# One block for all phases, and the inverse norm by power on GpSimd

## The diff under test

All four kinds of phase write functions that give one step of each engine, and one list orders the steps of all phases on every engine, in one block. No engine drains between phases, and no semaphore is cleared before the end; counts run on over both layers. Buffers that one phase takes over from another are guarded by waits on the earlier phase's semaphores. The hardware loops of three kinds of phase are unrolled. The order of the steps interleaves the end of each phase with the start of the next.

```diff
+def run(window, mlstm, causal, ffn):
+    for i in range(8):
+        window(i)
+    for i in range(2):
+        window(8 + i)
+        mlstm(i)
+    window(10)
+    window(11)
+    for i in range(2, 8):
+        mlstm(i)
+    mlstm(8)
+    causal(0, 0)
+    mlstm(9)
+    causal(0, 1)
+    mlstm(10)
+    causal(0, 2)
+    causal(0, 3)
+    mlstm(11)
+    causal(0, 4)
+    causal(0, 5)
+    mlstm(12)
+    for layer in range(DEPTH):
+        for i in range(6 if layer == 0 else 3, 32):
+            causal(layer, i)
+        for i in range(3):
+            causal(layer, 32 + i)
+            if i < 2:
+                ffn(layer, i)
+        causal(layer, 35)
+        ffn(layer, 2)
+        causal(layer, 36)
+        for i in range(3, 8):
+            ffn(layer, i)
+        for i in range(3):
+            ffn(layer, 8 + i)
+            if layer + 1 < DEPTH:
+                causal(layer + 1, i)
```

PSUM's eight banks are allocated once and shared by all phases. In causal attention, the inverse norm moves:

```diff
 # ScalarE
-                if live(i, 1, N):
-                    g = i - 1
-                    act.wait_ge(s_ssc, g + 1)
-                    act.activation(lss[:], ssc[:], ACT.Ln).then_inc(s_lss, 1)
-                    act.wait_ge(s_lss, g + 1)
-                    wait(act, s_rot, g)
-                    act.activation(inv[:], lss[:], ACT.Exp, scale=-0.5).then_inc(s_inv, 1)
 # GpSimd, after the two rsum of the tile
+                pool.wait_ge(s_ssc, G + 1)
+                pool.tensor_tensor(inv[:], ssc[:], c("eps")[:, 3:4].broadcast_to([P, 2 * LH]),
+                                   ALU.pow).then_inc(s_inv, 1)
                 pool.wait_ge(s_rsum, 2 * (G + 1))
                 pool.wait_ge(s_inv, G + 1)
                 wait(pool, s_rturned, 2 * G)
                 pool.tensor_tensor(rot[:], rsum[:], inv[:].unsqueeze(2).broadcast_to([P, 2 * LH, LHD]),
                                    ALU.mult).then_inc(s_rot, 1)
```

More of the change, by code:

```diff
@@ L11 @@
+from collections import namedtuple
 from contextlib import ExitStack
@@ L62 @@
 NSMALL = _at
-def ahead(n):
-    return not isinstance(n, int) or n > 0
 def wait(eng, sem, n):
-    if ahead(n):
+    if n > 0:
         eng.wait_ge(sem, n)
 def live(i, lag, n):
[L78 to L90, removed]
+    return 0 <= i - lag < n
 def group_rows(x, g):
-    return x[:, bass.ds(g * GT, GT), :]
-LAYER_INPUTS = ("wqkv", "lwo", "qks", "w1", "w2", "ffncols", "b2")
+    return x[:, g * GT:(g + 1) * GT, :]
+LAYER_INPUTS = ("lwo", "qks", "w2", "ffncols", "b2")
 class Semaphores:
@@ L113, in clear, with split_weights @@
         self.nc.all_engine_barrier()
[L116 to L125, removed]
+Phase = namedtuple("Phase", ("tensor", "scalar", "vector", "gpsimd", "sync"))
+XPARTS = ((0, 1), (1, 2), (2, 4), (4, 8))
+def split_weights(pool, t, name, layer):
+    w, hi, lo, done = t[name], t[f"{name}_hi"][layer], t[f"{name}_lo"][layer], t["split"][name, layer]
+    pool.tensor_copy(hi[:], w[:]).then_inc(t["s_split"], 1)
+    pool.wait_ge(t["s_split"], done - 1)
+    pool.tensor_tensor(lo[:], w[:], hi[:].bitcast(F32), ALU.subtract).then_inc(t["s_split"], 1)
 class Norm:
@@ L147, in norm_stats @@
     dve.wait_ge(nm.s_stats, (g + 1) * GT)
-    apart(dve, nm.s_apart)
     for j in range(GT):
@@ new lines, in gated_ffn, with sync, step, tensor @@
+def gated_ffn(t, dram, sb, ps, sem):
+    X, Y, c, k = t["X"], t["Y"], t["c"], t["causal"]
+    H2 = D // 2
+    NCH = len(HCH)
+    x_in = sb("f_x_in", [P, 2, GT, D])
+    stats, meanvar = sb("f_stats", [P, GT, 6]), sb("f_meanvar", [P, 2, GT, 2])
+    vareps, rstd = sb("f_vareps", [P, GT]), sb("f_rstd", [P, GT])
+    h = sb("f_h", [P, GT, D])
+    hT = sb("f_hT", [P, GN])
+    h_hi, h_lo = sb("f_h_hi", [P, 2, GN], F32R), sb("f_h_lo", [P, 2, GN], F32R)
+    gelu = sb("f_gelu", [P, 2, GN])
+    gated = sb("f_gated", [P, 2, NCH, GN])
+    for name, n in (("wqkv", 3 * INNER), ("w1", 2 * HID)):
+        for part in ("hi", "lo"):
+            t[f"{name}_{part}"].append(sb(f"{name}_{part}1", [P, n], F32R))
+    ps_shift = ps["Q"][:, 0, :].rearrange("p (j x) -> p j x", x=P)
+    ps_turn, ps_out = ps["Q"][:, 1, :], ps["R"][:, 1, :].rearrange("p (j d) -> p j d", d=D)
+    ps_a, ps_g = (ps["T"], ps["S"]), (ps["R"][:, 0, :], ps["Q"][:, 2, :])
+    s_shift, s_in, s_stats, s_meanvar, s_rstd = (sem(f"f_{n}") for n in ("shifted", "x_in_ready", "stats_done",
+                                                                  "meanvar_done", "rstd_ready"))
+    s_h, s_turned, s_hT, s_hhi, s_hlo = (sem(f"f_{n}") for n in ("h_ready", "h_turned", "hT_ready", "h_hi_ready",
+                                                          "h_lo_ready"))
+    s_a, s_g, s_gelu, s_gated, s_out, s_bias, s_bias2, s_res = (
+        sem(f"f_{n}") for n in ("a_done", "g_done", "gelu_ready", "gated_ready", "out_done", "bias_added", "x_added",
+                         "residual_done"))
+    s_store, s_vareps = sem("f_stored"), sem("f_variance_ready")
+    N = GROUPS
+    def sync(sp):
+        def step(layer, i):
+            if layer == 0 and i == 0:
+                sp.wait_ge(t["s_split"], t["split"]["w1", 0])
+                for name in ("wqkv", "w1"):
+                    sp.dma_start(t[name][:], dram[f"{name}1"]).then_inc(t["s_raw"], 16)
+            if layer == DEPTH - 1 and live(i, 3, N):
+                g = i - 3
+                sp.wait_ge(s_res, layer * N + g + 1)
+                dst = dram["out"].rearrange("(t p) f -> p t f", p=P)
+                sp.dma_start(dst[:, g * GT:(g + 1) * GT, :], group_rows(Y, g)).then_inc(s_store, 16)
+                if g == N - 1:
+                    sp.wait_ge(s_store, 16 * N)
+        return step
+    def tensor(pe):
+        def hidden(layer, G, par, chunks):
+            w_hi, w_lo = t["w1_hi"][layer], t["w1_lo"][layer]
+            for n in chunks:
+                m, b = HCH[n], (NCH * par + n) % 2
+                for bank, at, done, used in ((ps_g, HID, s_g, s_gelu), (ps_a, 0, s_a, s_gated)):
+                    wait(pe, used, NCH * G + n - 1)
+                    part = slice(at + n * P, at + n * P + m)
+                    out = bank[b][0:m, :]
+                    pe.matmul(out, w_hi[:, part], h_hi[:, par, :], start=True, stop=False)
+                    pe.matmul(out, w_hi[:, part], h_lo[:, par, :], start=False, stop=False)
+                    pe.matmul(out, w_lo[:, part], h_hi[:, par, :], start=False, stop=True).then_inc(done, 1)
+        def step(layer, i):
+            base, par = layer * N, i % 2
+            if live(i, 2, N):
+                if i == 2:
+                    pe.wait_ge(t["s_split"], t["split"]["w1", layer])
+                    pe.wait_ge(k["qkT"], 2 * TILES * (layer + 1))
+                    pe.wait_ge(k["sub"], TILES * (layer + 1))
+                    pe.wait_ge(k["pT"], TILES * (layer + 1))
+                pe.wait_ge(s_hlo, (base + i) - 1)
+                hidden(layer, base + i - 2, par, (0,))
+            if live(i, 3, N):
+                g = i - 3
+                G = base + g
+                w2 = t["w2"][layer]
+                if g == 0:
+                    pe.wait_ge(k["res"], TILES * (layer + 1))
+                pe.wait_ge(s_gated, NCH * (G + 1))
+                wait(pe, s_res, G)
+                for j in range(GT):
+                    for n, m in enumerate(HCH):
+                        mm = pe.matmul(ps_out[:, j, :], gated[0:m, 1 - par, n, j * P:(j + 1) * P], w2[0:m, n, :],
+                                       start=(n == 0), stop=(n == NCH - 1))
+                mm.then_inc(s_out, 1)
+            if live(i, 0, N):
+                if i == 0:
+                    pe.wait_ge(k["rcos"], 2 * TILES * (layer + 1))
+                    pe.wait_ge(k["rsin"], 2 * TILES * (layer + 1))
+                pe.wait_ge(k["res"], TILES * layer + GT * (i + 1))
+                wait(pe, s_in, 2 * (base + i))
+                pe.matmul(ps_shift[:, :, H2:D], c("shift"), Y[:, i * GT:(i + 1) * GT, H2:D],
+                          start=True, stop=True).then_inc(s_shift, 1)
+            if live(i, 1, N):
+                g = i - 1
+                G = base + g
+                pe.wait_ge(s_h, GT * (G + 1))
+                wait(pe, s_hT, G)
+                for j in range(GT):
+                    mm = pe.transpose(ps_turn[:, j * P:(j + 1) * P], h[:, j, :], c("ident"))
+                mm.then_inc(s_turned, 1)
+            if live(i, 2, N):
+                hidden(layer, base + i - 2, par, (1,))
+            if live(i, 2, N):
+                hidden(layer, base + i - 2, par, (2,))
+        return step
+    def scalar(act):
+        def gelus(layer, G, par, chunks):
+            cols = t["ffncols"][layer]
+            for n in chunks:
+                m, b = HCH[n], (NCH * par + n) % 2
+                act.wait_ge(s_g, NCH * G + n + 1)
+                wait(act, s_gated, NCH * G + n - 1)
+                act.activation(gelu[0:m, b, :], ps_g[b][0:m, :], ACT.Gelu,
+                               bias=cols[0:m, 3 + n:4 + n]).then_inc(s_gelu, 1)
+        def step(layer, i):
+            base, par = layer * N, i % 2
+            if i == 2:
```

(171 more changed lines are left out.)

2138 lines of the change are left out of this document (991 added, 1147 removed).

## The computation

```python
x = x + attention_window_5(layernorm(x))            # 16 heads of 8, softmax over 5 neighbours
x = x + mlstm(layernorm(x), ctx, ctx)               # 4 heads of 32, gates, per-head RMS norm
x = x + ffn(layernorm(x))

# ffn, for l in range(2):
h = shift_token(x)                                  # half of the columns come from the token before
q, k, v = split(h @ wqkv[l])                        # 8 heads of 64
q = q / clip(norm(q), 1e-12) * q_scale[l]
k = k / clip(norm(k), 1e-12) * k_scale[l]
q, k = rotary_xpos(q, k)
x = x + local_causal_attention(q, k, v) @ wo[l]
h = layernorm(shift_token(x))
a, g = split(h @ w1[l] + b1[l])
x = x + (a * gelu(g)) @ w2[l] + b2[l]
```

## Baseline

| what | value |
|---|---|
| median of 3 runs | 964.65 us (962.04 to 968.63) |
| the profiled execution, its own time | 966.47 us |
| its span | 964.7 us |
| busy share of the span: PE, DVE, POOL, ACT | 84%, 75%, 58%, 51% |
| window attention | 0 to 160.6 us |
| mLSTM | 160.6 to 301 us |
| causal attention, first layer | 301 to 552 us |
| one tile of it in the steady state | 7.22 us |
| gated FFN, first layer | 552 to 633 us |
| causal attention, second layer | 633 to 885 us |
| gated FFN, second layer | 885 to 964.7 us |

### Profiler output for the unedited kernel

One profiled execution on the slowest core, in us unless ns is written; L12 is line 12 of the kernel. 1 busy time (PEld: TensorE's weight loads), 2 busy tenths in 40 slices (PEclk: granted clock), 3 DMA queues, 4 the chain that ended last, 5 costly groups with the idle time before them and its releaser, 6 DMA issues. The chain is left out here.

```text
span 964.7 us, 22501 instructions
## 1 busy us (share of the span) xinstructions
PE 811.0 (84%) x8216; PEld 608.0 (63%) x8288; DVE 727.4 (75%) x1606; ACT 494.0 (51%) x1158; POOL 559.3 (58%) x417
## 2 busy tenths in 40 slices
PE   3788874877763899999999589868999999986997
PEld 1344432655542677788787468757788788774786
DVE  4588864478765888888888277769888888882885
ACT  3334301546634666666666334336666666653442
POOL 4286754345642777677677332337777777772442
PEclk8899975677766999999999879999999999996899
DMA  9000001011000000000000000000000000000011
GB/s 287 0 1 0 1 0 54 22 46 44 13 1 1 2 2 2 2 2 2 2 2 2 2 0 1 1 1 1 3 2 3 2 2 2 3 2 1 15 30 45
DMA packets 16758, 14.59 MB, mean 15 GB/s; under 512 B 1088, under 2 KB 14528, under 8 KB 16656
## 3 DMA queue, kind: packets, MB, share of 16 engines
q1 hardware_dynamic: 15984, 12.34, 4.1%
q10 hardware_dynamic: 672, 0.88, 0.3%
HBM read 11.12 MB, written 2.10 MB: 14 GB/s over the span
## 5 line engine op out<-in xcount | busy, mean ns | idle before, releaser
L1189 POOL TENSOR_TENSOR c_rot<-c_rsum,c_inv 128x1024 f32<-128x1024 f32 x64 | 121.8, 1903 | 112.9 <-ACT c_inv L1099 108.0
L1182 POOL TENSOR_TENSOR c_rsum<-c_rcos,c_rsin 128x512 f32<-128x512 f32 x128 | 160.6, 1275 | 37.0 <-DVE c_rsin L1137 36.4
L1136 DVE TENSOR_TENSOR c_rcos<-c_ps_qk,c_costab 128x512 f32<-128x512 f32 x128 | 87.9, 687 | 9.6 <-ACT c_sq L1057 9.6
L1126 DVE TENSOR_REDUCE c_ssum<-c_prob 128x8 f32<-128x512 f32 x64 | 43.9, 686 | 59.1 <-ACT c_prob L1092 59.1
L1137 DVE TENSOR_TENSOR c_rsin<-c_ps_qk,c_sintab 128x512 f32<-128x512 f32 x128 | 87.2, 681 | 0.0
L997 PE MATMUL c_ps_score<-c_qkT 64*64 64x64 f32 x2048 | 74.2, 222 | 11.6 <-issue 10.1
L1007 PE MATMUL c_ps_o<-lwo,c_oT 128*128 128x128 f32 x512 | 76.0, 293 | 3.1 <-ACT c_oT L1085 3.1
L1160 DVE TENSOR_REDUCE c_ss<-c_sq 128x16 f32<-128x1024 f32 x64 | 77.4, 1209 | 0.0
L1173 POOL TENSOR_TENSOR c_pnorm<-c_prob,c_sinv 128x512 f32<-128x512 f32 x64 | 66.7, 1043 | 18.2 <-DVE c_sinv L1129 18.2
L1067 ACT ACTIVATE c_x_hi<-c_ps_o 128x128 fp32r<-128x128 f32 x64 | 17.8, 277 | 114.7 <-PE c_ps_o L1013 114.7
L997 PEld LDWEIGHTS c_ps_score<-c_qkT 64*64 64x64 f32 x2048 | 65.4, 136 | 14.8 <-issue 14.8
(11 more groups left out here) (196 smaller groups left out, 2127.1 us busy)
## 6 DMA issues: line engine op xcount, KB each, us to landing
X<-in_x SPq DMA_DIRECT2D x8, 256.0 KB, 7.6
b_ctxT<-in_ctxT SPq DMA_DIRECT2D x8, 256.0 KB, 3.1
b_ctx<-in_ctx SPq DMA_DIRECT2D x8, 256.0 KB, 2.9
out<-Y SPq DMA_DIRECT2D x8, 256.0 KB, 2.3
wqkv<-in_wqkv SPq DMA_DIRECT2D x2, 768.0 KB, 7.0
w<-in_w SPq DMA_DIRECT2D x2, 341.0 KB, 7.9
lwo<-in_lwo SPq DMA_DIRECT2D x2, 256.0 KB, 7.6
const<-in_const SPq DMA_DIRECT2D x1, 480.0 KB, 4.8
```

The costliest lines, as they stand in the source:

```text
L1136: dve.tensor_tensor(rcos[:, heads], qk[:, heads], costab[:, heads], ALU.mult).then_inc(s_rcos, 1)
L1182: pool.tensor_tensor(rsum[:, heads], rcos[:, heads], rsin[:, heads], ALU.add).then_inc(s_rsum, 1)
L1189: pool.tensor_tensor(rot[:], rsum[:], inv[:].unsqueeze(2).broadcast_to([P, 2 * LH, LHD]), ALU.mult).then_inc(s_rot, 1)
```

## Measured

Change in run time: +5.7%.

The changed kernel takes 1018.97 us, the median of 4 runs (1017.99 to 1020.88); the kernel before took 963.35 us beside it (961.63 to 968.63). The ratio is 1.057, with a 95% interval of 1.0523 to 1.0617: the change makes the kernel 5.7% slower. The mean granted clock of TensorE is 0.901 in the profiled execution, against 0.899 before, so nothing points to the clock as a cause.

What follows compares the result with a forecast made beforehand. Causal attention, 64 tiles at 7.22 us, was taken as bound by TensorE's nearly full queue and an equally long loop through GpSimd; 964.65 - 60 (block) + 13 (power) = 918 us, range 893 to 980 us.

Steps and rivals of the forecast that it cites:

- the power: Causal attention: a power on GpSimd replaces ScalarE's logarithm and exponential; about 0.2 us more per tile, 64 times, +13 us.
- the block: Phase ends: barriers go and the ends of phases overlap, saving 60 us, higher clock included.
- The power's size: GpSimd in causal attention: 1.06 us measured on 128x4; 1.6 us taken as likeliest on 128x16.
- What GpSimd has room for: GpSimd in a causal attention tile: 5.45 us of work and 1.85 us idle, a gap the power fills.
- strongest way to slower: Causal attention: power grows with elements to some 3.6 us, +128 us, about 1035 us; slower by over 1%: 0.16.
- a loop through the sum of squares, GpSimd and TensorE: Causal attention tile: a loop through GpSimd, equal in length to TensorE's nearly full queue, 7.22 us a tile.
- a power of 1.1 us would be free: Causal attention: at 1.1 us the power just replaces logarithm and exponential, with no change in time.
- ScalarE's freed 0.4 us a tile: Causal attention: ScalarE gives back 0.4 us a tile, but the tile doesn't wait for it.
- window attention to mLSTM to causal attention: First two phase ends: 14 us saved at window to mLSTM, 16 us at mLSTM to causal.
- the two changes from causal attention to FFN: Phase ends from causal attention to FFN: 11 us saved at each of the two.
- FFN to causal attention: Phase end from FFN to causal attention: 8 us saved.

## Looking back

### Why the prediction was wrong

**The direction.** Forecast: faster, 918 us, with 893 to 980 us as the range. Measured: 1018.97 us against 963.35 us. The main cause is the power on GpSimd. It takes 2.91 us on 128 partitions x 16 columns, which brings GpSimd's work of a causal attention tile from 5.45 to 8.36 us; a tile took 7.22 us before and takes 8.37 us now, with GpSimd busy almost without a gap. With logarithm and exponential put back on ScalarE, and all else of the change kept, the kernel took 945.41 us: the power costs 74 us, and the rest of the change saves about 20. Two terms of the sum were wrong, and both on the same side: the power was put at +13 us, 61 too few, and the block at -60 us, 40 too many. The first alone turns the direction: with 74 us for the power, even the full 60 us saved would have left 979 us.

**The power's size: the step that failed first.** The prediction had one duration, 1.06 us for 4 columns, said that no row tells it for 16, and took 1.6 us as the likeliest, without a reason. The measured durations are 1.06 us for 4 columns, 1.65 for 8 and 2.91 for 16: about 0.15 us per column on top of 0.45. The trace of the kernel before had a hint that this guess passed over, an addition on GpSimd of 8 columns (busy us, mean ns, idle us before):

```profile
L529 POOL TENSOR_TENSOR gate_kv<-small 128x8 f32<-128x8 f32 x1 | 0.2, 205 | 0.0
```

If about 0.2 of the 1.06 us are what any small instruction costs, the rest is the power's own, and in proportion to the columns it gives some 3.6 us for 16. The measured 2.91 us is nearer to that than to 1.6.

**What GpSimd has room for was right.** The prediction had 1.85 us of idle time a tile on GpSimd, and named as its strongest way to slower a power that grows with its elements (3.6 us, +2 us a tile, about 1035 us; its terms add up to 1033; chance 0.16 of slower). That is what happened, with 2.91 in place of 3.6 us and +1.15 us a tile in place of +2. That the kernel's 1019 us came so near to 1035 is luck: the power cost 74 in place of 128 us, and the block saved 20 in place of 60. The chance was too small for a size that no row bounded on the side that mattered.

**Two limits.** The prediction saw a loop through the sum of squares, GpSimd and TensorE as long as TensorE's own work, and gave 0.2 us a tile and 13 us in all as the price of a power of 1.6 us. A power of 1.65 us, on 8 of the 16 columns with the rest left to ScalarE, bears that out: the tile took 7.34 us and the kernel 958.47 us, 13 us more than with none. The exact 13 is in part luck, since the tile grew by 0.12 us and not by 0.2, and the rest lies where the pipeline fills and drains. What the prediction did not say is that both limits bind. A power of constants on GpSimd, whose result nothing waits for, made the tile 8.20 us and the kernel 1007.06 us, so the total work alone costs 62 us. With half of GpSimd's sums left out and the power kept, GpSimd had time to spare, and the tile still took 7.93 us and the kernel 992.12 us; it waited in every second tile, as a loop does that closes over two tiles. The forecast that a power of 1.1 us would be free was not tested. That ScalarE's freed 0.4 us a tile bring nothing agrees with all runs, though none tests it alone.

**The block's saving: the other step that failed.** Forecast 60 us, measured 19 us between the traces (964.7 to 945.7 us) and 21.6 us between the times, with the norm on ScalarE in both. The terms:

- window attention to mLSTM to causal attention: forecast 30 us, measured 5.5 us lost. In the one block with the norm on ScalarE, mLSTM's first step comes 5.6 us earlier (its normalised output is at 195.3 in place of 200.9 us), but its eighth comes at 315.2 in place of 291.1 us. The last two of these steps took 44.5 us in place of 22.0; with the phases' steps in plain sequence they took 21.4 us, so what lengthens them is that they are interleaved with causal attention's first ones. In plain sequence the way from the first to the eighth took 96.4 us against 90.2 before; that GpSimd now splits weights and makes tables amid it is the likely reason for these 6 us.
- the two changes from causal attention to FFN: forecast 22 us, measured 14.6, of which 2.1 inside the first FFN. At the first change the later phase starts 17 us sooner after the earlier one's end, and the earlier one's last four tiles take 11 us longer.
- FFN to causal attention: forecast 8 us, measured 10.8. This one came near.

The mistake was to read the idle time at a phase end as time to be saved. PE is now busy 14.1 of 15 us at the end of mLSTM, where it was busy 0.7 of 15, and the granted clock there is 0.92 in place of 0.50, as the prediction had it, and still nothing was gained up to there. The last steps of a phase are chains of waits from engine to engine. A second phase in the same queues fills the idle time and makes those chains longer, where an operation that becomes ready has to wait for the other phase's operations in front of it: a sum over a tile's exponentials, ready at 545.71, started at 548.79 us, behind five kinds of operation of the FFN. This one case is read from a trace; how much of the whole loss it explains, beside waits for PSUM banks that the phases now share, stays open.

### What to carry to other kernels

Before work is moved to an engine with idle time in a loop, its duration in the very shape must be measured; with only a smaller shape at hand, a time in proportion to the elements has to be in the range as a likely case. Here a factor of four in columns made a factor of 2.7 in time, and 1.15 us times 64 undid all that the rest of the change won. The engine's idle time is the budget only if the moved operation also stays out of the chain that ends last: a power of 1.65 us, which fitted into the 1.85 us of idle time, still cost 13 us. Idle time where two pipelined phases meet is no measure of what interleaving them saves: here one block with interleaved ends lost 5.5 us over the first two such places and brought 7.7, 10.8 and 6.9 us at the other three, and against the same block with its phases in plain sequence, interleaving alone brought nothing at the first two and 4.8, 6.9 and 6.0 us at the others. The last steps of the earlier phase became longer while the later one started sooner.

### What the runs showed of the hardware

The power on GpSimd grows with the columns, 1.06 us for 4, 1.65 for 8, 2.91 for 16, and takes as long on constants (2.93 us) as on data (2.91 us). The Trainium skill, in GPSIMD Engine Reference, section "Elementwise — side-by-side cycle accounting", gives about 2.6 cycles per element for a two-input operation; with the 1.2 GHz that the page states for GpSimd, an estimate for 16 columns is 0.035 us. The trace agrees in size for the add (1.28 us for 512 columns, 2.5 ns each, where the page's figures make 2.2) and not at all for the power (about 0.15 us each), of which the page does not speak.

VectorE was held up by GpSimd. Two timelines of the changed kernel with the norm put back on ScalarE, GpSimd and then VectorE:

```profile
567.79 1.46 POOL L107 CAST wqkv_hi<-wqkv 128x1536 fp32r<-128x1536 f32 x1
569.34 3.43 POOL L109 TENSOR_TENSOR wqkv_lo<-wqkv,wqkv_hi 128x1536 fp32r<-128x1536 f32 x1
```

```profile
567.88 5.49 DVE L1365 TENSOR_SCALAR f_h<-f_x_in,f_meanvar,f_rstd 128x128 f32<-128x128 f32 x4
```

Four operations of VectorE that take 1.11 us together elsewhere took 5.49 us, and ended at 573.37, after the split of the weights on GpSimd at 572.77. The first two of them took 1.46 and 3.59 us and each ended 0.08 us after an operation of GpSimd that ran beside it (569.34 after 569.26, 572.85 after 572.77). The Trainium skill, in SBUF — State Buffer, section "SBUF: two separate sides", says that VectorE and GpSimd share one pair of ports, and that when a VectorE operation in a two-port mode or with two SBUF inputs meets a GpSimd operation, one of the two takes the pair for its whole instruction while the other is blocked. The trace agrees with the blocking; which mode these four are in, it does not show. The kernel before had this too, at 163 and 611 us (3.84 us for four, 6.20 for three), so the change moved it and did not bring it.
